# Which softmax tiles of layers 3 and 4 are transposed by DMA, and the order of adjacency loads and clips

## The diff under test

In layer 4 the odd groups have two of four heads (u % 4 == 0 and u % 4 == 2) transposed by DMA, where it was one; these units use larger staging, two buffers of it, in the bytes of weights that are no longer needed. In layer 3 the groups with one such head are the odd ones and no longer the even ones. The steps at which ScalarE takes some logarithms of adjacency tiles move. In layers 1 and 4 a pair of adjacency tiles is loaded after the transposes of the first unit of the next pair, no longer before them. The load of the later bias rows moves from unit 16 of layer 1 to behind its last unit, in two parts. At layer 1's end GpSimd adds both last residuals before it splits the weights of layer 3. The last four adjacency tiles of layer 4 are clipped by VectorE and no longer by GpSimd. Lines of the diff that only pass the new names along are left out.

```diff
-    return u % 4 == 0 and (a != 1 or u // 8 % 2 == 0)
+    odd = u // 8 % 2 == 1
+    return (u % 4 == 0 and (a != 1 or odd)) or (a == 2 and odd and u % 4 == 2)
...
-    return u // 4 % 2, u // 8 % 2
+    return u // 2 % 4, u // 8 % 2
+
+
+def slot_of(a, u):
+
+    if not by_dma(a, u):
+        return u % 4
+    return {0: 0, 4: 4, 2: 5, 6: 6}[u % 8]
+
+
+def before_in_slot(a, u):
+
+    return max((v for v in range(u) if slot_of(a, v) == slot_of(a, u)), default=None)
...
-LOGS_AT = [{11: 0, 15: 1, 22: 2, 30: 3, 38: 4, 46: 5}, {10: 0, 15: 1, 27: 2, 32: 3, 40: 4, 44: 5},
-           {6: 0, 14: 1, 22: 2, 30: 3, 38: 4, 46: 5}]
+LOGS_AT = [{11: 0, 15: 1, 22: 2, 30: 3, 38: 4, 46: 5}, {10: 0, 16: 1, 23: 2, 30: 3, 38: 4, 46: 5},
+           {6: 0, 14: 1, 24: 2, 30: 3, 40: 4, 46: 5}]
+CLIPS_AT = {21: 4, 25: 5, 37: 6, 41: 7}
...
-    return "act" if a and u % 16 == (8 if a == 1 else 9) else "dve"
+    return "act" if a and u % 16 == 9 else "dve"
...
-               for home in (w_o_both[:, :, :, :].rearrange("p a c n -> p (a c n)"), late_bytes, late_bytes)]
+               for home in (w_o_both[:, :, :, :].rearrange("p a c n -> p (a c n)"), late_bytes)]
+    split_last = w_down[:, :, :, :].rearrange("p s f n -> p (s f n)").rearrange("p (b s n) -> p b s n", b=2, s=2)
+    last_slots = w_up[:, :, :, :].rearrange("p s c n -> p (s c n)").bitcast(F32).rearrange("p (i n) -> p i n", i=2)
+    v_sixth = qkv_bytes[:, 0:NT * HD].bitcast(F16).rearrange("p (s m x) -> p s m x", s=2, m=NT)
...
+    def staged_parts(a, u):
+
+        if a < 2:
+            return [split_p[a][:, part] for part in range(2)]
+        nth = DMA_NTH[a, u] - DMA_NTH[2, 0]
+        return [split_last[:, nth % 2, part] for part in range(2)]
+
+    def v_of_head(h):
+
+        if h == 6:
+            return v_sixth
+        return v_parts[:, :, :, h // HG, :]
...
-                if u % 16 == 12:
-                    pair_done(0, u // 16)
-                if u == 16:
-                    sp.dma_start(rows[:, :, :], t["rows"][LATER_ROWS:].partition_broadcast(P)).then_inc(rows_in, 16)
+                if u % 16 == 0 and u:
+                    pair_done(0, u // 16 - 1)
+            sp.dma_start(rows[:, 0:2], t["rows"][LATER_ROWS:LATER_ROWS + 2].partition_broadcast(P)).then_inc(rows_in, 16)
+            pair_done(0, PAIRS - 1)
             for q in range(PAIRS):
                 sp.wait_ge(v_low, UNITS + 2 * (q + 1))
                 for i in range(2):
                     sp_load_adj(sp, NT + 2 * q + 4 + i)
+                if q == 0:
+                    sp.dma_start(rows[:, 2:], t["rows"][LATER_ROWS + 2:].partition_broadcast(P)).then_inc(rows_in, 16)
...
-            for u in range(0, UNITS, 4):
-                sp_turn_unit(sp, 2, u)
-                if u % 16 == 12 and u < 32:
-                    pair_done(2, u // 16)
+            for u in range(0, UNITS, 2):
+                if by_dma(2, u):
+                    sp_turn_unit(sp, 2, u)
+                if u in (16, 32):
+                    pair_done(2, u // 16 - 1)
...
-                nth, whole, (hi, lo) = DMA_NTH[a, u], probs_slot(a, u), (split_p[a][:, part] for part in range(2))
-                before = [v for b, v in DMA_UNITS[:nth - 1] if b == a][-1:]
+                nth, whole, (hi, lo) = DMA_NTH[a, u], probs_slot(a, u), staged_parts(a, u)
+
+                earlier = [v for b, v in DMA_UNITS[:nth - 1] if b == a]
+                before = earlier[-2:-1] if a == 2 else earlier[-1:]
                 pool.wait_ge(a_exp, exps_before[a] + u + 1)
+                if earlier:
+                    pool.wait_ge(p_split, nth - 1)
                 for v in before:
                     n, b = dma_home(v)
                     pool.wait_ge(turned_in[0][n][b], dma_count(a, v))
-                    pool.wait_ge(p_split, nth - 1)
...
+            residual(6)
+            residual(7)
+            bias(NT + 2)
+            bias(NT + 3)
             split_late(range(LATE_ENDS["down"], LATE_ENDS["qkv1"]))
-            residual(6)
-            bias(NT + 2)
-            residual(7)
-            for i in range(NT + 3, 2 * NT):
+            for i in range(NT + 4, 2 * NT):
...
-            split_unit(1, 0)
             split_v(1)
-            split_unit(1, 4)
             gate(2)
             gated(2)
+            split_unit(1, 8)
             gate(3)
+            split_unit(1, 12)
             gated(3)
             for pair in range(PAIRS):
 
                 pool.wait_ge(v_normed, 4 * (pair // 2 + 1))
                 add_row(pair, R_BO[1])
-            split_unit(1, 16)
-            split_unit(1, 20)
             gate(4)
             gated(4)
+            split_unit(1, 24)
             gate(5)
+            split_unit(1, 28)
             gated(5)
-            split_unit(1, 32)
             gate(6)
-            split_unit(1, 36)
             gated(6)
+            split_unit(1, 40)
             gate(7)
+            split_unit(1, 44)
             gated(7)
-            split_unit(1, 48)
-            split_unit(1, 52)
+            split_unit(1, 56)
+            split_unit(1, 60)
...
-            for n in range(2 * GROUPS):
-                split_unit(2, 4 * n)
-                if n == 0:
+            for u in range(0, UNITS, 2):
+                if by_dma(2, u):
+                    split_unit(2, u)
+                if u == 0:
                     split_v(2)
-                if n in (4, 5, 8, 9):
-                    clip(3 * NT + 4 + (4, 5, 8, 9).index(n))
...
+            def weigh_parts(a, group, m, term):
 
                 v_part, p_part = TERMS[term]
-                return pe.matmul(bank_o[0:HD, :], v_parts[:, v_part, m, group % 2, :],
-                                 pt_parts[:, group % 2, :, p_part, m, :].rearrange("p (n j) q -> p n j q", n=2)[:, :, 0, :],
-                                 start=(m == 0 and term == 0), stop=(m == NT - 1 and term == 2), skip_group_check=True)
+                for j in range(HG):
+                    if by_dma(a, 8 * group + j):
+                        last = pe.matmul(bank_o[32 * j:32 * j + 32, :], v_of_head(HG * (group % 2) + j)[:, v_part, m, :],
+                                         pt_parts[:, group % 2, :, p_part, m, :].rearrange("p (n j) q -> p n j q", n=2
+                                                                                           )[:, :, j, :],
+                                         start=(m == 0 and term == 0), stop=(m == NT - 1 and term == 2),
+                                         skip_group_check=True)
+                return last
...
+                                weigh_parts(a, group, m, 0)
+                            for j in range(HG):
+                                if by_dma(a, 8 * group + j):
+                                    continue
                                 h = HG * g + j
                                 last = pe.matmul(
                                     bank_o[32 * j:32 * j + 32, :], v_sb[:, m, h * HD:(h + 1) * HD],
                                     pt[:, group % 2, :, m, :].rearrange("p (n j) q -> p n j q", n=2)[:, :, j, :],
                                     start=(m == 0), stop=(m == NT - 1), skip_group_check=True)
                             if by_dma(a, 8 * group):
-                                weigh_parts(group, m, 1)
-                                last = weigh_parts(group, m, 2)
+                                weigh_parts(a, group, m, 1)
+                                last = weigh_parts(a, group, m, 2)
...
+            def clip(k):
+
+                i = 3 * NT + k
+                tile = ring_adj[:, i % 4, :]
+                dve.wait_ge(adj_in[i % 4], 16 * (i // 4 + 1))
+                dve.tensor_scalar(tile, tile, ADJ_MIN, None, ALU.max).then_inc(v_clip, 1)
...
+                    if a == 2 and s in CLIPS_AT:
+                        clip(CLIPS_AT[s])
```

More of the change, by code:

```diff
@@ L323, in graph_layers @@
     var_eps, rstd = small[:, 224:232], small[:, 232:240]
-    low_units = sb("low_units", [P, 8])
+    low_units = sb("low_units", [P, 12])
     v_parts = sb("v_parts", [P, 2, NT, 2, HD], F16)
@@ L350, in graph_layers @@
     kw_hi, p_mask, p_x, v_recip = sem("kw_hi"), sem("p_mask"), sem("p_x"), sem("v_recip")
-    a_wide = sem("a_wide")
+    a_wide, v_clip = sem("a_wide"), sem("v_clip")
     cat_in = [sem(f"cat_in{g}") for g in range(3)]
     v_lift, p_hi, p_split, p_v = sem("v_lift"), sem("p_hi"), sem("p_split"), sem("p_v")
-    turned_in = [[[sem(f"turned_in{part}{n}{b}") for b in range(2)] for n in range(2)] for part in range(2)]
+    turned_in = [[[sem(f"turned_in{part}{n}{b}") for b in range(2)] for n in range(4)] for part in range(2)]
     y_out = sem("y_out")
@@ L383, in probs_slot, with low_slot, lift_slot @@
     def probs_slot(a, u):
-        if u % 8 == 4:
+        slot = slot_of(a, u)
+        if slot < PROBS:
+            return probs[:, slot, :]
+        if slot == PROBS:
             return qkv_bytes[:, 0:N] if a == 0 else spare[:, :]
-        return probs[:, u % PROBS, :]
-    def low_slot(u):
```

(57 more changed lines are left out.)

## The computation

```python
# layer 1 (a = 0): attention, 8 heads of 32, biased by log(adj + 1e-9) and a row and a column term
x = x + softmax(q k^T / sqrt(32) + a_i + c_j + b + log(adj + 1e-9)) v
# layer 2: graph attention with one score per pair
x = x + softmax(leaky(q_i + k_j + (1 - adj) * -1e9)) feat
# layer 3 (a = 1): pre-norm attention, bias 2*adj - 1, weights times (0.25 + 0.75*adj), then a feed-forward part
x = x + renorm(softmax(q k^T / sqrt(32) + 2*adj - 1) * (0.25 + 0.75*adj)) v @ Wo + bo
x = x + gelu(norm(x) @ Wf1 + bf1) @ Wf2 + bf2
# layer 4 (a = 2): attention, bias log(max(adj, 1e-8)), output projection, layer norm
x = norm(x + softmax(q k^T / sqrt(32) + log(max(adj, 1e-8))) v @ Wo.T + bo)
```

## Where the time went without the edit

| | before |
|---|---|
| median of 3 runs | 581.41 us (579.2 to 581.92) |
| profiled execution, time | 576.96 us |
| its span (slowest core) | 575.1 us |
| busy PE / DVE / ACT / POOL | 519.9 / 467.5 / 427.7 / 318.2 us |
| granted TensorE clock, by core | 0.969 to 0.984 |

### One profiled run, no edit

The page is one execution under the profiler, slowest core; times in us unless marked ns, Lnnn a source line. Parts: engine busy times, 40 slices in busy tenths (PEclk is TensorE's granted clock), DMA queues, the critical chain, the costliest instruction groups (busy, mean ns, idle before and its releaser), DMA issues.

```text
span 575.1 us, 11673 instructions; the slowest of 8 cores (569.0 to 575.1 us)
## 1 busy us (share of the span) xinstructions
PE 519.9 (90%) x4378; PEld 351.0 (61%) x4378; DVE 467.5 (81%) x900; ACT 427.7 (74%) x733; POOL 318.2 (55%) x222
## 2 busy tenths in 40 slices
PE   6988989999878998859999999988999799999994
PEld 4555666666667883536566766645765566766662
DVE  4799979999559986876989899676247899899977
ACT  4579979998435545678989988685436899999970
POOL 1068789797844405866887834239032457483431
PEclk9999989999999898998999999999999899999998
DMA  8998788557402323992313131210029875644331
GB/s 250 198 180 161 184 173 155 106 150 127 130 1 78 142 74 56 143 133 74 57 30 100 39 111 38 75 55 1 2 44 133 133 140 83 142 78 59 78 72 73
DMA packets 102535, 58.31 MB, mean 101 GB/s; under 512 B 86608, under 2 KB 93520, under 8 KB 102224
## 3 DMA queue, kind: packets, MB, share of 16 engines
q1 hardware_dynamic: 102480, 57.58, 49.6%
HBM read 26.10 MB, written 1.05 MB: 47 GB/s over the span
## 4 chain that ended last, share of the span: by engine, by line
PE 44%; DVE 18%; POOL 14%; issue 9%; ACT 8%; DMA 4%; SPq 1%; POOLq 0%; DVEq 0%; ACTq 0%
PE bank_tr L922 13%; PE bank_sc L502 11%; PE bank_sc L913 7%; PE bank_o L969 6%; DVE probs L1342 6%; POOL w_o_both L788 3%; PE bank_o L929 3%; DVE pt L1399 3%; ACT probs L1216 3%; POOL ring_adj L474 2%; DVE pt L602 2%; PE bank_tr L1008 2%; DVE probs L1569 2%; DMA q_cat<-pt 2%; POOL w_o_both L783 1%
## 5 line engine op out<-in xcount | busy, mean ns | idle before, releaser
L1216 ACT ACTIVATE probs<-probs,low_units 128x1024 f32<-128x1024 f32 x168 | 192.9, 1148 | 20.8 <-DVE low_units L1342 14.4
L1342 DVE CUSTOM_DVE_ANT_0 probs<-bank_sc,ring_adj 128x1024 f32<-128x1024 f32 x168 | 203.3, 1216 | 4.9 <-PE bank_sc L913 4.5
L922 PE MATMUL bank_tr<-ident,probs 128*128 128x128 f32 x1248 | 172.6, 280 | 14.9 <-ACT pt L1180 8.9
L922 PEld LDWEIGHTS bank_tr<-ident,probs 128*128 128x128 f32 x1248 | 142.6, 143 | 61.3 <-issue 18.6
L1399 DVE COPY pt<-bank_tr 128x512 f32<-128x512 f32 x152 | 104.5, 688 | 28.1 <-PE bank_tr L922 26.4
L913 PE MATMUL bank_sc<-k_cat,q_cat 96*128 96x512 f16 x384 | 113.7, 385 | 13.9 <-DVE low_units L1342 6.1
L1180 ACT ACTIVATE pt<-bank_tr 128x512 f32<-128x512 f32 x168 | 97.9, 589 | 20.3 <-PE bank_tr L922 19.9
L969 PE MATMUL bank_o<-pt,v_sb 128*32 128x256 f32 x1216 | 101.5, 387 | 0.8 <-ACT pt L1180 0.8
L929 PE MATMUL bank_o<-pt,v_parts 128*32 128x256 f16 x480 | 65.9, 276 | 4.2 <-DMA pt<-w_o_both 3.4
L929 PEld LDWEIGHTS bank_o<-pt,v_parts 128*32 128x32 f16 x480 | 40.9, 96 | 36.1 <-issue 33.0
L913 PEld LDWEIGHTS bank_sc<-k_cat,q_cat 96*128 96x128 f16 x384 | 34.5, 99 | 33.8 <-issue 13.9
(11 more groups left out here) (131 smaller groups left out, 828.5 us busy)
## 6 DMA issues: line engine op xcount, KB each, us to landing
ring_adj<-in_adj SPq DMA_DIRECT2D x32, 512.0 KB, 4.4
q_cat<-pt SPq DMA_DIRECT2D x36, 128.0 KB, 5.3
staged<-in_w_late SPq DMA_DIRECT2D x15, 256.0 KB, 3.7
k_cat<-pt SPq DMA_DIRECT2D x18, 128.0 KB, 3.7
k_cat<-pt SPq DMA_DIRECT2D x9, 256.0 KB, 7.2
rows<-in_rows SPq DMA_DIRECT2D x1, 1152.0 KB, 9.3
x_sb<-in_x_rows SPq DMA_DIRECT2D x1, 1024.0 KB, 12.1
pt<-in_w_first SPq DMA_DIRECT2D x3, 256.0 KB, 6.2
```

The source lines that it names most:

```text
L922: last = pe.transpose(bank_tr[:, turn.bank((*key, i)), q * P:(q + 1) * P], src[:, (4 * i + q) * P:(4 * i + q + 1) * P], ident[:, :])
L1216: act.activation(probs_slot(a, s), probs_slot(a, s), ACT.Exp, scale=-1.0, bias=lift_slot(s) if by_dma(a, s) else low_slot(s), accum_out=su ...
L1342: dve.tensor_tensor_reduce(probs_slot(a, u), bank_sc[:, 2 * (u % 2):2 * (u % 2) + 2, :], ring_adj[:, tile % 4, :], -1.0, BIG, ALU.add, ALU ...
```

## Expected

No single engine was taken to bound layer 4: VectorE, ScalarE and TensorE all had to lose work. Terms of 3, 2.9 and 2 us off, 1.5 and 1.4 us added, gave 5 us off: 576.4 us, between 568.5 and 583.5 us.

## On the chip

| | before | after |
|---|---|---|
| median | 580.31 us (577.31 to 581.92) | 587.49 us (585.33 to 595.38) |
| profiled execution, time | 576.96 us | 585.33 us |
| its span (slowest core) | 575.1 us | 583.5 us |

A forecast was written before the change was run, and what follows sets the result against it.

The forecast's parts named there:

- I count 3 us off layer 4: Layer 4: eight units newly turned by DMA drop copies and transposes, VectorE gains four clips of 0.7 to 1.2 us; 3 us less.
- 1.4 us net: Middle of layer 1: later loads may make ScalarE's logarithm wait, but transposes come sooner and a large load goes; 1.4 us added.
- the strongest way to the other side: Logarithms wait 3 to 4 us at each of three layer 1 pairs, last transposes cost 4 us: about 586 us; slower 0.13.
- About 2.9 us off: End of layer 1: GpSimd adds the last group sooner, no longer behind the weight split and a bias; 2.9 us off the chain.
- 2 us off: Start of layer 3: GpSimd is relieved where ScalarE waited 2.21 us for it; 2 us less.
- 1.5 us: Tail: unit 62 needs a GpSimd split and two DMA transposes where a PSUM copy was enough; 1.5 us added.

## Review

### Why the prediction was wrong

The forecast was 576.4 us, 5 us faster; the kernel took 587.49 us, 1.3% slower. The main cause is a wait that the forecast did not look for: the four clips of layer 4 moved to VectorE at steps 21, 25, 37 and 41, and the loads that they need moved behind the transposes of units 16 and 32. VectorE stood 3.5 to 4.2 us at one clip and 2.3 to 2.6 us at another, on every core. Moving the clips two to four steps later, and two logarithms with them, with all work and the order of all transfers left alone, took layer 4 (from its first to its last biased unit) from 122.8 us to 116.4 us and the kernel to 580.92 us.

- "I count 3 us off layer 4": this is the step that failed. It counted the copies that go and took the clips at 0.7 to 1.2 us each, as work, and layer 4 grew by 5.9 us instead. The clips' own time was sized about right, 0.7 to 1.6 us each. What was missed is when the clip's tile arrives. Even with the clips moved to where they don't wait, layer 4 is only 0.5 us shorter than before (116.4 us against 116.9 us): the second head of the odd groups, now turned by DMA, is worth 3.4 us inside layer 4, measured against the same kernel with one head, and the clips on VectorE with the later loads take 2.9 us of it. The forecast had noticed, for layer 1, that the same move of loads makes a logarithm wait; in layer 4 it never asked that question, though there the waiting engine is VectorE, whose next unit TensorE and ScalarE both need.
- "1.4 us net" for layer 1's middle, and the strongest way to the other side, 3 to 4 us at each of three logarithms: the mechanism is there (ScalarE waited 4.66 us for the load on one core), but at one of the three only, and layer 1 became 0.3 us longer, within the scatter: over seven executions with the same code for it, it took 116.6 to 119.4 us, against 117.3 us before. The kernel before had lost the same time three units later, where its product waited 2.1 to 4.7 us for DMA transposes that stood in the queue behind loads, and that wait is gone. This is what the forecast set against the logarithm's wait, so its reasoning held here; only the size, 1.4 us, can't be told from zero. The total that the sentence named, 586 us, was nearly met, by another way. So the right question was asked in the layer where it didn't matter.
- "About 2.9 us off" at the end of layer 1: this failed too. The difference was read on one core; as a median of the eight, the last residual ended 14.23 us behind the last biased unit, 12.98 us with the new order, and 13.05 us in a changed kernel with the old order put back, so the new order gains 0.1 us. And the step stopped at the residual. The preparation of an adjacency tile and the weight split that moved behind it run beside VectorE's first four row sums, which take 3.84 us in place of 1.69 us, and the small operations behind them are slower too (one 0.98 us in place of 0.16 us). The stretch grew from 85.6 to 88.2 us. With the old order put back it is 84.9 us, and the kernel 3.5 us faster than the same one without.
- "2 us off" in layer 3: the size came out, 3.5 us in the changed kernel's profile and 2.0 us in those of six further kernels with the same layer 3, but not by the reason given. ScalarE's wait is gone (2.21 us was one core's; the others had 0.3 to 1.4 us), and the layer is up to 5.0 us ahead at unit 19. By unit 28 this is given back: those six kernels are then 0.2 to 0.3 us behind the kernel before. The 2.0 us come later in the layer, where the groups with a head turned by DMA are now the odd ones. No run took that apart, and the number is in part luck.
- "1.5 us" for the tail: right in its mechanism, too small. The product waits 3.82 us for the last unit's DMA transposes; it starts only 1.0 us later than before, but the pause of TensorE is followed by a granted clock of 0.59 over 4 us, and the end is 2.6 us later. With the clips moved later the wait and the start are the same, the granted clock over 4 us is 0.50, and the tail is 3.7 us longer than before. With the last group left at one head the tail is 17.4 us, as before. That experiment takes the wait and the slow clock away together; their shares are read from the trace alone.
- What the place of the load is worth was not in the forecast at all. Putting the loads of layer 4 ahead again gave only 1.3 us of the layer back. By the trace they then delay the transposes of unit 14, for which TensorE waits 3.1 to 3.8 us in the first odd group, against at most 1.6 us with the loads behind; that this wait is what keeps the layer long is argued from the trace, no run took it away.
- The forecast began by reading all three engines at nine tenths or more in every slice of layer 4. The page of before has 7 or 8 tenths in some: TensorE 7 in the first full slice, VectorE 8 in two. The conclusion drawn, that work has to go from all three, doesn't hang on it.

The Trainium skill, page SBUF — State Buffer, section Who interferes with whom, says that a VectorE instruction with two SBUF inputs contends with a GpSimd instruction that reads SBUF. By that rule the trace agrees: the row sums, whose two inputs are both in SBUF, took 0.42 us with GpSimd idle, 1.25 us beside the preparation of an adjacency tile and 1.36 us beside the weight split, while the biasing of the scores, which has one input in PSUM, stayed at 1.20 to 1.23 us beside GpSimd's splits throughout.

What stays open: how much of the clips' price in layer 4 is their own time. With one head in every group and the clips moved later, layer 4 takes 119.8 us against 116.9 us before; its four clips took 3.9 us of VectorE, and its trace puts the loss at the clips (0.2 us ahead of the kernel before at unit 25 and 1.4 us behind at unit 28, 2.9 us behind at unit 44), but no run took the clips alone back to GpSimd.

### What to carry to other kernels

When an operation moves to another engine or another step, write beside it the step at which its input lands, and do this for every place where the same edit is made. Ask what the engine that is freed runs next, and beside whom. The last units of a pipeline belong on the path with the shortest way to the end, even where the longer way is cheaper in the middle: here the second head gave 3.4 us in the middle and cost 3.7 us in the tail, and with it kept in the middle alone, the clips later and the old order at layer 1's end the kernel took 574.6 us, 1% less than before.

### What the runs showed of the hardware

- VectorE's clip of 128x1024 float32 in SBUF took 0.69 us where nothing ran on GpSimd, 1.22 us when it started 0.4 us into a GpSimd operation of 1.04 us, and 2.06 us when it started 0.6 us into a GpSimd subtraction of 2.14 us: in both cases it ended 0.5 us behind the GpSimd operation.
- After 3.8 us in which TensorE stood idle, its granted clock was 0.59 over the next 4 us, a mixture of the two levels of 1.2 and 2.4 GHz, and 0.99 in the window behind that.
- Two loads of 512 KB ahead of two DMA transposes in the same queue went with a wait of 3.1 to 3.8 us of the product that reads these, against at most 1.6 us with the loads behind.
